# Fourteen products with the identity left out around the first row turn of a decoder layer

### Which function is being tuned?

```
# x, ctx: (8, 128, 512) float32; every core computes one of the 8
x = x + mamba(layernorm(x))            # below
x = x + cross_attention(layernorm(x), ctx, ctx)
x = x + experts(layernorm(x))
return x

# mamba, its first part
proj = hidden @ W_in.T                 # 512 -> 2 * 1024
x, gate = proj[..., :1024], proj[..., 1024:]
x = silu(causal_conv4(x))
ts, Bm, Cm = split(x @ W_x.T)          # 32, 16, 16, each rms-normalised
dt = softplus(ts @ W_dt.T + b_dt)
# then a scan over the 128 positions with 16 states per channel
```

### What does the change do?

The ten products ahead of the row turn and the four behind it go, and so does the line with their two counts. TensorE's first work is then the turn itself. Nothing else is edited; the two products with the mask late in the program (`KEEP_WARM`) stay.

```diff
-WARM_UPS, MORE_WARM_UPS = 10, 4
...
             eng.wait_ge(const_ok, 6)
-            for _ in range(WARM_UPS):
-                mm(bank[7][:, 0:SEQ], ident[:, :], ident[:, :], start=True, stop=True)
             turn_rows()
-            for _ in range(MORE_WARM_UPS):
-                mm(bank[7][:, 0:SEQ], ident[:, :], ident[:, :], start=True, stop=True)
```

### What does the profiler show before the change?

The page is one execution under the profiler, slowest core; times in us unless marked ns, Lnnn a source line. Parts: engine busy times, 40 slices in busy tenths (PEclk is TensorE's granted clock), DMA queues, the critical chain, the costliest instruction groups (busy, mean ns, idle before and its releaser), DMA issues.

```text
span 194.4 us, 3265 instructions; the slowest of 8 cores (171.6 to 194.4 us)
## 1 busy us (share of the span) xinstructions
PE 186.9 (96%) x1177; PEld 168.9 (87%) x1177; DVE 106.7 (55%) x201; ACT 113.9 (59%) x333; POOL 115.9 (60%) x89
## 2 busy tenths in 40 slices
PE   5999898999999999999998999999999999999994
PEld 5998697999997778778868989898989898988894
DVE  4376289899999979855140341414141414164473
ACT  2467389977998599720027638473747373755130
POOL 5004024999999999723004794977696858529220
PEclk9998888888888888888888888888888888889999
DMA  3999589999999970000015940065746550000001
GB/s 64 303 308 333 205 133 282 356 337 330 354 340 337 337 280 3 0 0 0 5 61 182 283 182 3 0 219 212 233 202 206 228 219 0 0 0 0 3 0 54
DMA packets 6477, 32.06 MB, mean 165 GB/s; under 512 B 861, under 2 KB 1533, under 8 KB 3902
## 3 DMA queue, kind: packets, MB, share of 16 engines
q1 hardware_dynamic: 6462, 31.87, 49.8%
HBM read 31.58 MB, written 0.28 MB: 164 GB/s over the span
## 4 chain that ended last, share of the span: by engine, by line
PE 91%; DVE 3%; ACT 3%; POOL 1%; issue 1%; POOLq 0%; DVEq 0%
PE bank L1058 24%; PE bank L1199 18%; PE bank L1050 5%; PE bank L1051 5%; PE bank L1052 5%; PE bank L1088 5%; PE bank L1243 5%; PE bank L1216 4%; PE bank L1176 4%; PE bank L1064 2%; PE bank L1252 2%; PE bank L1097 1%; PE bank L1192 1%; PE bank L1038 1%; ACT pr L633 1%; PE bank L1136 1%
## 5 line engine op out<-in xcount | busy, mean ns | idle before, releaser
L435 POOL TENSOR_TENSOR w_big_lo<-w_big,wd_hi 128x2048 fp32r<-128x2048 f32 (+1 forms) x9 | 36.8, 4090 | 22.4 <-ACT wd_hi L641 22.4
L1199 PEld LDWEIGHTS bank<-ch,ident 128*128 128x128 f32 x256 | 36.9, 223 | 6.1 <-issue 6.1
L569 ACT ACTIVATE bank<-dt,na 128x127 f32<-128x127 f32 x128 | 39.0, 353 | 0.0
L1199 PE MATMUL bank<-ch,ident 128*128 128x128 f32 x256 | 37.8, 308 | 0.0
L1058 PEld LDWEIGHTS bank<-xt,wq_sb 128*128 128x128 f32 x256 | 35.6, 223 | 1.1 <-issue 0.6
L1058 PE MATMUL bank<-xt,wq_sb 128*128 128x128 f32 x256 | 35.7, 307 | 0.0
L411 POOL TENSOR_TENSOR dbu<-dtu,bbc 128x1024 f32<-128x1024 f32 x14 | 32.9, 2366 | 0.8 <-ACT bbc L581 0.5
L836 DVE TENSOR_TENSOR_SCAN bank<-bank,dbu 128x512 f32<-128x512 f32 x25 | 30.1, 1219 | 1.3 <-ACT bank L569 1.3
L633 ACT ACTIVATE pr<-sm,nmx 128x128 f32<-128x128 f32 x32 | 12.5, 390 | 19.7 <-DVE nmx L916 19.7
L926 DVE TENSOR_TENSOR pt_lo<-bank,pt_hi 128x512 fp32r<-128x512 f32 (+1 forms) x9 | 5.7, 631 | 21.1 <-ACT pt_hi L653 21.1
L851 DVE TENSOR_TENSOR ch<-bank,cbc 128x512 f32<-128x512 f32 x25 | 16.8, 675 | 0.0
(11 more groups left out here) (162 smaller groups left out, 344.5 us busy)
## 6 DMA issues: line engine op xcount, KB each, us to landing
w_big<-in_w_d SPq DMA_DIRECT2D x8, 1024.0 KB, 10.9
wq_sb<-in_w_q SPq DMA_DIRECT2D x8, 1024.0 KB, 13.6
w_big<-in_w_x_in SPq DMA_DIRECT2D x4, 512.0 KB, 8.1
w_big<-in_w_gate SPq DMA_DIRECT2D x4, 512.0 KB, 13.1
w_kv<-in_w_k SPq DMA_DIRECT2D x4, 512.0 KB, 10.8
wo_sb<-in_w_out SPq DMA_DIRECT2D x1, 2048.0 KB, 15.6
w_kv<-in_w_v SPq DMA_DIRECT2D x1, 2048.0 KB, 19.9
w_kv<-in_w_a SPq DMA_DIRECT2D x1, 1024.0 KB, 6.8
```

What stands on the lines that cost most here:

```text
L435: nc.gpsimd.tensor_tensor(wd_lo[:, s, heads], wd_sb[:, s, heads], wd_hi[:, g % WD_HI_SLOTS, heads].bitcast(F32), ALU.subtract).then_inc(wd ...
L569: last = act(bank[q % 4][:, SEQ * n + 1:SEQ * (n + 1)], dt[:, c, 1:], ACT.Exp, scale=na[:, c, PART * j + n:PART * j + n + 1])
L1199: ins = mm(to, ident[:, :], ch[:, q % CH_SLOTS, SEQ * n:SEQ * (n + 1)], start=False, stop=q % PARTS == PARTS - 1 and n == PART - 1)
```

### How fast was the old version?

| What | Before |
| --- | --- |
| median of the runs | 196.54 us |
| the profiled execution's own time | 196.19 us |
| span of its slowest core | 194.4 us |
| TensorE (PE) busy | 186.9 us, 96% |
| ScalarE (ACT), GpSimd (POOL), VectorE (DVE) busy | 113.9, 115.9, 106.7 us |
| chain that ended last | PE 91%, DVE 3%, ACT 3% |
| granted TensorE clock of core 0, 10 to 12 us and 14 to 16 us | 1.00 and 0.81 |

### Faster or slower?

Run time went up by 0.51%.

The kernel without the fourteen products takes 197.13 us (median of 26 runs, 196.21 to 198.09); the kernel before, beside it, 196.35 us (23 runs, 195.90 to 197.65). The ratio is 1.0051, 95% interval 1.0034 to 1.0068: slower by about half a per cent, or 0.78 us. On other chips, and in some executions, fewer or no cores fall to the granted clock of 0.81 that core 0 shows in the earlier trace rows, and the time is then near 177 us; so the experiments compare cores of equal clock.

What follows compares the result with a forecast made beforehand. TensorE was taken to bound the opening. A loss of 1.1 to 2.2 us at the low pace, less 1.0 gained, gave 0.1 to 1.2 us, middle 0.7: 197.2 us predicted, range 195.5 to 199.2.

Steps and rivals of the forecast that it cites:

- the cost reaches the end: After the opening: convolution and ssm products wait on in_x, so its delay of 0.1 to 1.2 us reaches the end.
- TensorE runs at a low pace until it has been at work, and then at the upper level: Opening on TensorE: 232 ns a record taken as the lower clock level (1.2 GHz), 128 ns as the upper (2.4).
- The forecast's 128 ns: Pace of in_x before the change, 8.18/64 us a record, taken as the upper clock level (2.4 GHz).
- the low pace costs 1.1 to 2.2 us: in_x from 7.5 us on runs 2.5 to 5 us at the low pace, 45% of it lost: 1.1 to 2.2 us.
- The pace was forecast to rise between 10 and 12.5 us: During in_x: with PE's first work at 6.4 us, the faster pace was expected between 10 and 12.5 us.
- the four behind the turn hold these products back: Between turn and in_x: xt's first copy ends at 7.46 us, in_x starts at 8.45; removal gives at most 1.0 us.
- the ten hold back nothing: Ahead of the turn: the ten leave PE at 6.62 us, xn's first half is written about 6.2, so the turn stays.

### Why was the prediction right in sum, and where a step missed?

The forecast was 197.2 us, 0.7 over the kernel before; measured were 197.13 us, and 0.78 us over before's median of 196.35 beside it.

**The main cause is the low pace of the first products with `w_x_in`.** With the ten identity products ahead of the row turn left out, TensorE comes to them from idleness. Two kernels show it that let the row turn start at the same 6.4 us: with the ten products ahead of it, those 64 records took 7.38 and 7.62 us on two cores; with an idle wait ahead of it, 9.14 and 8.69, from the same start near 7.6 us and without a wait for weights. Over all executions on one chip the mean spans of cores with a granted clock of 0.985 or more were 173.19 us before, 173.32 with the ten kept and the four left out, 173.93 with the idle wait and 173.89 with none of the fourteen, with errors of 0.07 to 0.15. That the cost reaches the end held too: span less the end of these products is 177.6 to 178.0 us on every core with a clock near 0.85, and 156.5 to 156.9 on those at 1.00, before and after.

**On the cores that set the measured time, the size is not shown.** They are those with a mean clock near 0.85. In the two profiles their spans average 193.8 us before (six cores) and 194.2 after (four), and these products end 0.31 us later there against 1.67 on the cores at 1.00. Over all executions such cores average 194.63 us without the fourteen, and 194.46 in the kernel before on another chip. The time also rises with the number of cores that fall: without the fourteen, executions with two cores near 0.85 took 196.34 us in the mean, with four 197.07, with six 197.24 and with eight 197.50. How many fell in the executions of the kernel before beside them is known of one alone (six, 196.19 us). So part of the 0.78 us may be the number of cores that fell.

**That TensorE runs at a low pace until it has been at work, and then at the upper level: held.** Before, the ten took 4.64/20 = 232 ns a record, later ones 115 on cores whose clock did not fall. The forecast's 128 ns for the later ones came from a core whose clock fell to 0.81 among them. The clock row shows the low level itself where the pace fell back. One core of the kernel with the ten kept and the four left out waited 2.96 us for weights; busy times by stretch (after each stretch its length, then PE, PEld, DVE, ACT and POOL, granted clock, DMA share, GB/s):

```profile
7.00:9.00 2.00, 0.00 (x0) 0.00 (x0) 0.34 (x1) 0.01 (x1) 0.00 (x0) 1.00 0.93 283
9.00:9.50 0.50, 0.00 (x0) 0.00 (x0) 0.00 (x0) 0.00 (x0) 0.00 (x0) 0.88 1.27 396
9.50:10.50 1.00, 0.66 (x3) 0.66 (x4) 0.23 (x1) 0.16 (x1) 0.00 (x0) 0.50 1.07 299
10.50:12.50 2.00, 2.00 (x11) 2.00 (x11) 0.23 (x1) 1.89 (x3) 0.00 (x0) 0.50 0.96 330
...
13.00:15.00 2.00, 2.00 (x20) 2.00 (x19) 1.39 (x6) 0.92 (x2) 0.00 (x0) 1.00 0.96 278
```

At 0.50, which is 1.2 GHz, 11 records stand in 2 us in whole or in part; at 1.00, 2.4 GHz, 20. At its first work, in the kernel before, the row reads 1.00 while the ten run at 232 ns a record, so there the records' spacing has to be read. The Trainium skill says of this, in "TensorE: Matmul & The Clock Gate", Part 1, that "the default state is throttled, and activity releases the throttle"; these rows agree.

**That the low pace costs 1.1 to 2.2 us: held, at the lower end of it in the mean.** From first to last record the 64 records took 1.22 us more in the mean over the profiled cores (9.01 against 7.79). The 7.79 holds four cores whose clock fell to 0.81 during them; on cores at 1.00 it was 9.29 us over four against 7.62 over two, 1.67 more and the middle of the forecast. The pace was forecast to rise between 10 and 12.5 us. By the records in each half microsecond it rose near 9.0 us on two cores, and as late as 13 and 14 us on the two that had waited longest for weights: the spread was wider than forecast, on both sides.

**That the four behind the turn hold these products back, and give 1.0 us when removed: the missed size.** The products started only 0.37 us sooner, and that is with the ten gone as well. With only the four left out they started at 7.82 and 8.38 us in two profiles, against 7.93 before: seven and six of the eight cores then waited for the first weights, up to 2.96 us. What stood behind the four was mostly the weights' landing, which the forecast, made from one core on which they had landed in time, did not price. Nor did it price what a wait costs once the upper level is reached. On some cores the clock then falls to 0.50 for some 3 us, and their mean clock lies between 0.985 and 0.995. With only the four left out that holds for 31 of 106 cores (of those at 0.985 or more), in the kernel before for 44 of 304, and in the two kernels with none of the fourteen for 3 of 180. On one chip the other cores took 172.78 us with only the four left out and 173.02 before, these 174.74 and 174.55. So the four cost some 0.2 us where the clock holds; where it falls a core loses 1.5 to 2.0 us, and that came twice as often without them.

**That the ten hold back nothing: wrong on cores whose rows land early.** It was read from core 0. On core 7 of the kernel before, VectorE wrote the normalised rows from 4.72 us:

```profile
4.72 0.73 DVE L724 TENSOR_SCALAR xn<-xres,mv,rstd 128x256 f32<-128x256 f32 x2 [0.67 <-ACT rstd L486]
```

and the turn still began at 6.41. Without the ten the earliest turns began at 5.34 and 5.35 us. That gain was swallowed by the weights and the low pace: holding the turn at 6.4 us again cost nothing (173.93 against 173.89 us).

The sum came out near in part by luck. Forecast were 1.65 us lost (the middle) less 1.0 gained, 0.65; the profiled cores show 1.22 lost less 0.37 gained, 0.85. Both terms were too high, and the errors nearly cancel.

**Left open.** The ratios of whole kernels, each set by its slowest core, span about 1% and do not separate the kernel with the ten kept and the four left out from the one with the idle wait (1.0024 and 1.0015); core spans and timelines do. That the four spare cores a fall of the clock to 0.50 by bridging the wait for weights is read from those counts and not shown: some of the falls came near 30 us, and with only the ten left out 20 of 90 cores had one. How often cores fall to 0.81 differed between chips and executions. On one chip none of 24 executions without the ten had a core near 0.85, and 11 of 41 with the ten had; on another 9 of 14 without them had, and 14 of 23 with them. Whether the opening plays a part in that is not settled.

### What carries over to other kernels?

Work without a result, put where TensorE would idle ahead of its first real products, can be worth its place: here it cost next to nothing, as inputs or weights mostly landed later than it ended. What it wins can be lost again if a wait follows: with only the four left out the clock fell to 0.50 at these products on four of sixteen profiled cores. Price it by the pace of the first real products with and without it, from record spacing, and check on every core what ends the wait, as inputs land at other times on other cores. A shift at the start of a chain that TensorE mostly fills can arrive at its end, as it did here to within 0.4 us.

### What did the runs show of the hardware that was not expected?

The fall of the granted clock to 0.81 came for pairs of cores: in the profile after, cores 0, 1, 6 and 7 ended with a mean clock of 0.845 and the other four at 0.999 or more. The same page of the Trainium skill, "TensorE: Matmul & The Clock Gate", Part 1, describes a current limit at 13/16 of the clock (0.8125), which agrees in size, and lets it take a whole die; here cores 0 and 1 fell while 2 and 3, of the same die, did not, so the measurement decides. The two cores of a pair fell close together: before, cores 4 and 5 between 12.0 and 12.5 us, 0 and 1 near 13.0, and 6 and 7 between 36.5 and 37.0.

The fall also came at other times in the two profiles. Busy times by stretch of core 0, before and then after:

```profile
12.50:13.00 0.50, 0.50 (x7) 0.50 (x6) 0.47 (x3) 0.50 (x2) 0.00 (x0) 0.94 1.06 344
...
15.50:16.00 0.50, 0.50 (x7) 0.50 (x6) 0.50 (x2) 0.45 (x2) 0.00 (x0) 1.00 0.99 369
16.00:16.50 0.50, 0.50 (x5) 0.38 (x4) 0.47 (x3) 0.26 (x3) 0.22 (x1) 0.91 1.03 393
16.50:17.00 0.50, 0.50 (x5) 0.50 (x5) 0.47 (x3) 0.50 (x3) 0.40 (x1) 0.81 1.10 401
```

After, it fell past 16.0 us, and between 15.5 and 16.5 on all four cores that fell; on core 0 before it fell between 12.5 and 13.0 us. Some 3.4 us at 1.00 in place of 0.81 are worth 3.4 x 0.19 = 0.6 us of work: an estimate of what such a core got back. Two of six cores before fell only near 37 us, and it is one execution of each kernel, so that the opening moves the fall is not shown.
